# Second query transpose, index loads, halves of the last matrix and the attention residual moved to other units of a one-core attention and lookup-FFN kernel

**Trace summary.** How to read it: one execution, slowest core, us unless ns; L and a number is a source line. 1 busy time by engine, 2 the same in 40 slices (tenths; PEclk the granted TensorE clock), 3 DMA queues, 4 the chain that set the end, 5 groups by cost and what they waited for, 6 DMA issues and landing times. The chain is left out here.

```text
span 311.0 us, 7210 instructions
## 1 busy us (share of the span) xinstructions
PE 240.4 (77%) x2672; PEld 167.3 (54%) x2672; DVE 240.6 (77%) x496; ACT 206.9 (67%) x386; POOL 157.9 (51%) x308
## 2 busy tenths in 40 slices
PE   5994027768235369779999999789999988999886
PEld 5651005445124246547657656556656755767865
DVE  4798747999627699967799799869889968976242
ACT  0564029876407377777879969958978977994322
POOL 1576620769508345595467457438538524344420
PEclk9998555955559555958999999999999997999999
DMA  7759998999969965589989979989999997997300
GB/s 268 264 223 220 198 296 187 228 211 229 230 148 227 197 135 110 104 140 215 157 136 261 198 163 193 179 191 188 212 215 176 204 229 158 183 174 156 66 2 34
DMA packets 166550, 56.79 MB, mean 183 GB/s; under 512 B 161522, under 2 KB 164724, under 8 KB 165748
## 3 DMA queue, kind: packets, MB, share of 16 engines
q1 hardware_dynamic: 164560, 53.75, 88.3%
q10 hardware_dynamic: 1956, 2.59, 2.3%
HBM read 13.85 MB, written 2.11 MB: 51 GB/s over the span
## 5 line engine op out<-in xcount | busy, mean ns | idle before, releaser
L807 DVE TENSOR_SCALAR_CACHE_REDUCE ctxT_sb<-S 128x1024 f16<-128x1024 f32 x128 | 152.7, 1218 | 27.9 <-PE S L995 27.2
L624 ACT ACTIVATE work<-S,ebias 128x1024 uint16<-128x1024 f32 x80 | 88.8, 1112 | 58.8 <-DVE ctxT_sb L807 58.7
L995 PE MATMUL S<-keysT,qT 64*128 64x512 f16 x256 | 55.5, 433 | 41.8 <-DMA qT<-qparts 25.7
L624 ACT ACTIVATE spread<-S,ebias 128x1024 uint16<-128x1024 f32 x48 | 53.2, 1112 | 6.5 <-DVE ctxT_sb L807 6.2
L995 PEld LDWEIGHTS S<-keysT,qT 64*128 64x128 f16 x256 | 12.4, 95 | 61.4 <-issue 17.8
L495 POOL TENSOR_TENSOR vT<-vT 128x256 f32<-128x256 f32 x21 | 15.3, 729 | 47.0 <-ACT vT L658 47.0
L798 DVE TENSOR_SCALAR marks<-spread,group_sb 128x1280 bf16<-128x1280 bf16 (+3 forms) x60 | 33.3, 596 | 6.8 <-issue 4.5
L469 POOL TENSOR_TENSOR parts<-parts 128x160 f32<-128x160 f32 (+3 forms) x30 | 15.2, 507 | 44.4 <-ACT parts L633 30.7
L1053 PE MATMUL B<-yT,wg 128*128 128x128 f32 x144 | 26.2, 307 | 0.2
L1084 PE MATMUL S<-pickers,marks 128*128 128x48 bf16 (+1 forms) x536 | 23.4, 202 | 3.8 <-DVE marks L798 3.5
L1084 PEld LDWEIGHTS S<-pickers,marks 128*128 128x128 bf16 (+1 forms) x536 | 20.7, 109 | 6.9 <-DVE marks L798 3.6
(11 more groups left out here) (158 smaller groups left out, 441.9 us busy)
## 6 DMA issues: line engine op xcount, KB each, us to landing
spread<-idx_dram SPq DMA_DIRECT2D x2, 736.0 KB
spread<-idx_dram SPq DMA_DIRECT2D x4, 368.0 KB
spread<-idx_dram SPq DMA_DIRECT2D x2, 688.0 KB
spread<-idx_dram SPq DMA_DIRECT2D x4, 344.0 KB
spread<-idx_dram SPq DMA_DIRECT2D x2, 640.0 KB
spread<-idx_dram SPq DMA_DIRECT2D x4, 320.0 KB
idx_dram<-idx SPq DMA_DIRECT2D x3, 344.0 KB, 3.5
ctxT_sb<-ctxT SPq DMA_DIRECT2D x2, 512.0 KB, 3.7
```

The source lines that it names most:

```text
L624: nc.scalar.activation(probs[pair_buffer(p)][:, j, :], score_buffer(u)[:, :], ACT.Exp, bias=ebias[u % 3][:, :], scale=-1.0, accum_out=psum ...
L807: nc.vector.tensor_scalar(junk[:, u % 2, :], score_buffer(u)[:, :], math.log(PMAX), None, ALU.add, ALU.min, accum_out=ebias[u % 3][:, :]). ...
L995: last = nc.tensor.matmul(score_buffer(u)[:, c * HALF:(c + 1) * HALF], qT[t % 2][c * R:(c + 1) * R, h, :], keysT[c * R:(c + 1) * R, h, :], ...
```

**Old kernel.**

- time, median of 3 runs: 312.35 us (310.38 to 312.87)
- the profiled execution's own time: 313.16 us
- its span in the profile: 311.0 us
- busy, whole span: TensorE / VectorE / ScalarE / GpSimd: 240.4 / 240.6 / 206.9 / 157.9 us
- start of unit 0's scores: 42.31 us
- 42.3 to 92.7 us: TensorE, VectorE, ScalarE busy; granted clock: 29.57, 38.47, 30.41 us of 50.4; 0.60
- 92.7 to 135 us, the same: 27.72, 36.23, 27.41 us of 42.3; 0.66
- 180 to 290 us, the same: 100.36, 91.87, 91.41 us of 110; 0.98
- TensorE waited for a query tile's transpose: 2 times, 25.7 us

**Reference program.**

```python
def xattn(x, cond, Wq, bq, Wkv, bkv, Wp, bp):
    q = (x @ Wq + bq).reshape(1, B * N, H, hd)
    kv = (cond @ Wkv + bkv).reshape(1, -1, 2, H, hd)
    k, v = (kv[:, :, 0], kv[:, :, 1])
    # heads to the front, q scaled by hd ** -0.5
    q = _fq_sym(q, axis=-1)          # rounded to 255 levels
    k = _fq_sym(k, axis=-1)
    v = _fq_sym(v, axis=2)
    attn = softmax(einsum('bhqd,bhkd->bhqk', q, k))
    attn = _fq_unsigned(attn, axis=-1)
    out = einsum('bhqk,bhkd->bhqd', attn, v)
    return out @ Wp + bp

def ffn(x, lut, gate_idx, up_idx, down_idx):
    gate = einsum('bsh,oh->bso', x, lut[gate_idx])
    up = einsum('bsh,oh->bso', x, lut[up_idx])
    h = silu(gate) * up
    return einsum('bsh,oh->bso', h, lut[down_idx])

x = x + tanh(g_xattn[0]) * xattn(layernorm(x), ctx_2048, ...)
x = x + tanh(g_ffn[0]) * ffn(layernorm(x), lut, ...)
```

**Patch.** Five moves, no arithmetic changed. (1) The query tile 1 is projected in unit 2 instead of 6, and so transposed in unit 10 instead of 14. (2) The load of x's tiles 1 to 7 goes from the sync queue to the end of ScalarE's queue; the index loads of matrices 1 and 2 go from there to the sync queue, behind the first query transpose; their casts go into ScalarE's units 0 and 1, their writes to DRAM into the sync queue's units 1 and 4, and GpSimd clears the weights later. (3) The last matrix is decoded in order of column halves, so that its first six pieces wait for the first half alone; the second half is broadcast in unit 17 instead of 15. (4) The residual of attention moves from head slot 12 to 13 (in the last tile it stays), and the Newton steps behind it from 13 to 14. (5) The six down products go from three slots of two to slots 14 and 15 with three each.

```diff
-             [(2, (f, j), JG, P if f < FCH - 1 else FR) for f in range(FCH) for j in range(0, C // IR, JG)]
+             [(2, (f, j), JG, P if f < FCH - 1 else FR) for j in range(0, C // IR, JG) for f in range(FCH)]
...
-        ON, OTR, OST, OPROJ, RESID, NEWTON = 6, 7, 8, 11, 12, 13
-        DOWN = (13, 14, 15)
+        ON, OTR, OST, OPROJ = 6, 7, 8, 11
+        DOWN = {14: (0, FCH // 2), 15: (FCH // 2, FCH)}
...
+        def residual_slot(t):
+
+            return 13 if t < NT - 1 else 12
...
-            return 6 if n == 1 else (n - 2) * H + 12
+            return 2 if n == 1 else (n - 2) * H + 12
...
-        SPREADS = {3: (1, 0), 7: (1, 1), 11: (2, 0), 15: (2, 1)}
+        KEEPS = {1: 1, 4: 2}
+        SPREADS = {3: (1, 0), 7: (1, 1), 11: (2, 0), 17: (2, 1)}
...
@@ sync
-            sp.dma_start(x_sb[:, 1:NT, :], x.rearrange("(t p) c -> p t c", p=P)[:, 1:NT, :]).then_inc(s["in_x"], 16)
...
             transpose_q(0)
-            keep_indices(1)
-            keep_indices(2)
+            for m in range(1, MATS):
+                sp.dma_start(idx_sb[m], idx[m, :, :]).then_inc(in_idx[m], 16)
             spread_indices(0, 1)
...
+                if u in KEEPS:
+                    keep_indices(KEEPS[u])
                 if u in SPREADS:
@@ gpsimd
-                if t and h == NEWTON:
+                if t and h == residual_slot(t) + 1:
                     newton(t - 1)
...
             quantise_q(0, 2)
-            clear_weights()
...
                 pool.tensor_scalar(wp_sb[:, k, :], ...)
+            clear_weights()
@@ scalar
-            for m in range(1, MATS):
-                act.dma_start(idx_sb[m], idx[m, :, :]).then_inc(in_idx[m], 16)
+            act.dma_start(x_sb[:, 1:NT, :], x.rearrange("(t p) c -> p t c", p=P)[:, 1:NT, :]).then_inc(s["in_x"], 16)
...
             store_qz(0)
-            indices_to_16_bits(1)
             first_part(2)
-            indices_to_16_bits(2)
             first_part(3)
...
                     norm_x(range(*x_group(u + 1)))
+                if u + 1 in (1, 2):
+                    indices_to_16_bits(u + 1)
@@ vector
-                if m == 2 or (at + n) * C > HEAD_COLS[m]:
+                if at[1] * F >= HEAD_COLS[m] if m == 2 else (at + n) * C > HEAD_COLS[m]:
                     dve.wait_ge(in_spread[m][1], 16 * len(SPREAD_PARTS))
...
-                if t and h == RESID:
+                if t and h == residual_slot(t):
                     residual(t - 1)
                     guess_rstd2(t - 1, 0)
-                if t and h == (RESID + 1 if t < NT - 1 else RESID):
+                if t and h == (residual_slot(t) + 1 if t < NT - 1 else residual_slot(t)):
                     guess_rstd2(t - 1, 1)
@@ tensor
                 if t >= 2 and h in DOWN:
-                    i = DOWN.index(h)
-                    if i == 0:
+                    if DOWN[h][0] == 0:
                         pe.wait_ge(s["x1_ready"], t)
-                    down(t - 2, range(FB * i, FB * (i + 1)))
+                    down(t - 2, range(*DOWN[h]))
```

**Forecast.** The prediction took the sync (SP) queue to hold the kernel up to unit 20 and TensorE from unit 34. Gains of 3 + 6 + 4 + 0.5 = 13.5 us, less about 1 us for new queue waits, gave 299.8 us, range 294.5 to 306.

**After the run.** Run time went down by 3.1%.

| | before | after |
|---|---|---|
| time, median | 312.23 us (4 runs) | 302.57 us (4 runs, 301.2 to 304.41) |
| ratio | | 0.9686, 95% interval 0.9642 to 0.973 |
| span of the profiled execution | 311.0 us | 301.1 us |
| busy TensorE / VectorE / ScalarE / GpSimd, us | 240.4 / 240.6 / 206.9 / 157.9 | 244.7 / 242.7 / 206.7 / 157.1 |

The busy times hardly move, TensorE's rises by 4.3 us: what went is waiting. The next rows are of the timeline of the sync queue after the change, the lines that answer to the earlier trace rows and the few that stand between unit 10 and unit 20 (start, duration, queue, line, operation).

What follows compares the result with a forecast made beforehand.

Steps and rivals of the forecast that it cites:

- 6 us for the query tile and 4 us for the halves: Ahead of unit 20: second query tile's earlier transpose gains 6 us; ending VectorE's 4.5 us wait for both halves gains 4.
- unit 18 would still wait for the probabilities of unit 13: At unit 18: unit 13's probabilities still sit behind a broadcast, and with three pair buffers unit 18 waits for them.
- Net 3 us gained at the start: Start of the unit chain: x off the sync queue brings an earlier start, partly taken back; about 3 us gained net.
- The first broadcast, expected near 15 us: Start of the sync queue: with x's load moved away, the first broadcast comes near 15 us; idle until 21.73 us before.
- The first query tile, expected some 8 us earlier: Start: first query tile some 8 us earlier, but units then wait for VectorE's work ahead of the loop, ending at 37.2 us.
- the two casts inside units 0 and 1 take back about half: Units 0 and 1: two casts of 1.34 us each, 1.4 MB of indices and queued V transposes take back about half.
- About 1 us for new waits in a crowded DMA queue: DMA queue: new waits there take about 1 us off the summed gain of 13.5 us.
- TensorE sets the pace from unit 34, 0.5 us gained: From unit 34: TensorE, 91% busy, sets the pace; VectorE's six projection waits, 7.4 us together, vanish, yet only 0.5 us gained.

**Why the prediction was right in its time and where its steps missed.**

The forecast was 299.8 us, within 294.5 to 306; the kernel took 302.57 us, ratio 0.9686 (0.9642 to 0.973). It got there by a sum in which two terms were too small, two were left out, and one rested on a wrong picture. That it came within 2.8 us is in part luck: up to unit 34 it had counted 4.8 us too many, from there to unit 124 3.9 us too few, and it had nothing for the 1.7 us lost behind the last unit.

**The main cause of the gain** is that two gates in series ahead of unit 20 were opened together. (A unit is one head of one token tile; unit n "comes" when its exponential starts.) One was the transpose of the second query tile, for which TensorE idled 10.58 us; the other was VectorE's wait for both column halves of the last matrix's indices, 4.52 us, which the decoding by halves removes. With the query tile moved alone the kernel took 311.04 us, ratio 0.991 (0.9869 to 0.995): VectorE's wait grew to 6.38 us and ended at 103.0 us, nearly where it had ended, and unit 20 came 0.9 us earlier. With all of the change but the halves it took 307.95 us and unit 20 came 1.0 us earlier than before; with all but the query tile 308.05 us and 0.9 us. With these two moves alone it took 307.06 us, ratio 0.9791 (0.9688 to 0.9893), and unit 20 came 7.0 us earlier; with the whole change 10.4 us. The moved loads make most of that difference: with them put back unit 20 came 3.2 us later, and at unit 34, where the whole change leads by 7.2 us, 5.3 us were left.

**"6 us for the query tile and 4 us for the halves", added up.** Their sum was near, the picture was not. I treated the two waits as independent. The query tile alone is worth 0.9 us at unit 20, all of the change without it 0.9 us, all without the halves 1.0 us, and the pair alone 7 us. The sum held only because both were in the change. That unit 18 would still wait for the probabilities of unit 13 was right: it waited 2.60 us.

**"Net 3 us gained at the start."** Unit 0 did start 3.4 us earlier, and the V transposes 3.0 us. The first broadcast, expected near 15 us, came at 19.12 us against 21.73, 2.6 us of the 6.7 I counted. The write of the first indices is issued at about 11 us in both kernels, and it took 8.2 us to land instead of 10.6. I had put the whole delay on the load of x ahead of it in the sync queue; most of it stayed with x gone. The first query tile, expected some 8 us earlier, came 3.4 us earlier, and it was still its transpose that the first scores waited for (10.14 us), not VectorE's work ahead of the loop, as I had it, though that ended only just before (38.8 us). That the two casts inside units 0 and 1 take back about half was right: they cost 2.0 us between units 0 and 3 (9.67 us instead of 7.70 in every kernel that has them there), and the lead was 1.4 us at unit 3. The Trainium skill, "DMA: Bandwidth & Descriptors", section "Issuing engines are not separate DMA queues", says that transfers issued by different engines run on the same 16 DMA engines and interleave; by that rule moving x to the other queue shares the engines anew and takes nothing away, and the trace agrees for the larger part of the wait. Whether the 2.6 us came from x's other queue, or from the 1.4 MB of later indices that left this stretch in the same change, was not tried apart.

**What the earlier projection costs was left out.** By unit 12 the start's gain of 3.4 us had become a loss of 2.0. The 2.0 us of the casts I had counted; the rest, 3.2 us between units 3 and 8, is the projection of the second query tile in unit 2, which my sum had at nothing. From unit 3 to unit 8 the kernel before took 11.2 us and the kernel after 14.4; with the projection alone put back to unit 6 it took 11.6, and with the projection alone moved in the kernel before 15.3. Four products of 2.06 us together and a bias of 0.82 us stand between the scores of units 3 and 4, at the lower of the two clock levels (granted clock 0.51 from 40 to 55 us, of 2.4 GHz), and VectorE idles 2.08 us for them.

**"About 1 us for new waits in a crowded DMA queue"** was mis-sized. Unit 24 waits 4.09 us for the probabilities of units 18 and 19, whose transpose spends 6.21 us behind the broadcast of the last half. The chain's lead falls there from 10.4 to 6.9 us. The queue is not the gate at unit 20, but it is the next one, and it takes back a third of what the two open gates gave.

**"TensorE sets the pace from unit 34, 0.5 us gained"** failed, as the term measured 4.4 us from unit 34 to unit 124. TensorE's busy share of 91% was read as the pace. But VectorE waited for the output projection once in each tile, 0.98 to 1.06 us in five of them and 2.36 us in one; behind that wait it did the residual and its statistics before the next unit's maximum, and ScalarE waited 1.79 us for that maximum in tile 3. In the whole tiles 3, 5 and 6 the 16 units now take 0.8 to 0.9 us less: the step from slot 12 to slot 13 fell from 2.98 to 1.09 us, and 1.1 us of those 1.9 was lost again, 0.3 and 0.5 us in the steps behind slots 13 and 14 and 0.25 us at slot 1, where the later Newton steps arrive. With the residual and down products put back the stretch from unit 38 to unit 124 took 132.9 us instead of 127.9. The kernel took 306.67 us, ratio 0.9749 (0.9616 to 0.9882), which by itself is not clear of the whole change's 0.9686; the slots in the trace are. The later residual and the thicker down products were put back together, so their shares are not told apart. The Trainium skill, "Perfetto Trace Analysis", section "Identifying the Most-Contended Engine", says that TensorE's matmul busy share is no good measure of how close a kernel is to its limit, because matmuls are pipelined; this case's trace agrees: the busy share was 100.36 us of 110, and 5 us came out of such tiles with the same products.

**Two small losses at the end of the sum.** The later Newton steps push GpSimd's last weight sums behind them, and TensorE waits 1.79 us for these once, ahead of unit 37; with the residual and the down products put back, units 34 to 37 took 1.5 us less. Behind the last unit the profiled execution ran 3.6 us at the lower clock, where an output projection took 1.86 us instead of 1.03; that goes with 1.7 us of its span. The clock fell there in three of the eight profiled executions: after the whole change, with the halves put back (0.56, output projection 1.91 us) and with the two moves alone (0.57, 1.80 us), and in none of the five others. So it does not follow from any one part of the change; why it falls in some and not in others, at nearly the same work, stays open.

By parts of the trace: 7.2 us at unit 34 (predicted 12), 4.4 us more to unit 124 (predicted 0.5), 1.7 us lost in the tail (predicted none), 9.9 us of span.

**What to carry to other kernels.**

Before adding up waits of one stretch, ask of each gate where the next one ends in absolute time: a wait that ends at 91 us is worth little by itself while the next one ends at 103 us. A single move that does next to nothing may be half of a gain; try it together with the next gate. And a busy share over 90% doesn't say that the engine sets the pace: look in the repeating tile for a slot that takes far longer than its work, here 2.98 us where 1.09 us is enough.

**What the runs showed that I had not expected.**

The price of moving the same 2.9 us projection into unit 2 depended on what stood beside it. Between units 3 and 8 it cost 4.14 us with the old places of loads and casts (15.33 against 11.19 us) and 2.77 us with the new ones (14.39 against 11.62 us). The runs show this difference of 1.4 us, not its mechanism.

The new places of loads and casts alone were worth nothing at unit 12 with the projection late (73.30 against 73.19 us), though unit 0 came 2.2 us earlier: the casts inside the units cost 2.0 us. It pays to count such a stretch from its own first unit. Unit 0 itself came at 44.3 to 45.2 us in the four kernels with the old places and at 40.9 to 42.1 us in the four with the new ones, and this spread of about 1 us between kernels with the same work ahead of the loop lies in every comparison by absolute time at the start.
